# Six wide blocks through VectorE's squares and GpSimd's copies, and another order of the row blocks

### Which function is being tuned?

```python
def _L0_gnn_ref(x, evals, evecs, t):          # x 4096 x 128, evecs = adj, 4096 x 4096, all float32
    t_eff = jnp.clip(t[0], 1e-08, None)
    x_spec = jnp.einsum('nk,nc->kc', evecs, x)
    coefs = jnp.exp(-evals * t_eff)[:, None]
    out = jnp.einsum('nk,kc->nc', evecs, coefs * x_spec)
    return out
x = _layernorm(x + _L0_gnn_ref(x, evals, adj, t), axis=-1)
```

### What was edited?

Blocks 0 to 5 all go over VectorE's squares and the small copies; blocks 6 and 7 alone are still turned by TensorE. The squares of a block are made at units 50, 52, 55, 58, 61 and 64, and its y at 57, 59, 62, 65, 68 and 71, counted in the loops of VectorE and ScalarE. The copies land in four buffers (two of `landed`, two of `rows`) in place of two, the squares stand in three parts of `x_raw` that are used twice, and there is a semaphore for each landing buffer. In the second pass each block takes the row blocks in the order 0, 1, 2, 6, 3, 7, 4, 5, and the host lays out the matrix to match.

```diff
--- before.py
+++ after.py
@@ -31,7 +31,8 @@
 WARM = 8
 HALF = W // 2
 MOVED = 5
-EARLY = range(3, 6)
+EARLY = range(0, 6)
+K_ORDER = [0, 1, 2, 6, 3, 7, 4, 5]
 Q = 32
 BACK = 10
 EPS = 1e-5
@@ -101,7 +102,7 @@
         x_turned_loaded = sem("x_turned_loaded")
         added = sem("added")
         spectra_ready = sem("spectra_ready")
-        spectra_landed = [sem(f"spectra_landed{i}") for i in range(2)]
+        spectra_landed = [sem(f"spectra_landed{i}") for i in range(T)]
         moved_hi_ready = sem("moved_hi_ready")
         moved_lo_ready = sem("moved_lo_ready")
         squares_ready = sem("squares_ready")
@@ -216,19 +217,29 @@
 
         def early_squares(b):
 
-            return x_raw[:, (MOVED + b - EARLY.start) * W:(MOVED + b - EARLY.start + 1) * W]
-
-        def early_landed(b, m):
-
-            return landed[:, b % 2].rearrange("p (q m c) -> p m q c", m=T, c=Q)[:, m]
+            at = MOVED + (b - EARLY.start) % (BLOCKS - MOVED)
+            return x_raw[:, at * W:(at + 1) * W]
+
+        def early_landed(b):
+
+            i = (b - EARLY.start) % T
+            return landed[:, i] if i < 2 else rows[:, i - 2].rearrange("p m c -> p (m c)")
+
+        def early_tile(b, m):
+
+            return early_landed(b).rearrange("p (q m c) -> p m q c", m=T, c=Q)[:, m]
+
+        def spectra_copies(b):
+
+            return 16 * T * T * ((b - EARLY.start) // T + 1)
 
         def squares_due(u):
 
-            return [b for b in EARLY if HEAD + 2 + 2 * (b - EARLY.start) == u]
+            return [b for b in EARLY if HEAD + 2 + 14 * (b - EARLY.start) // 5 == u]
 
         def early_due(u):
 
-            return [b for b in EARLY if HEAD + 10 + 4 * (b - EARLY.start) == u]
+            return [b for b in EARLY if HEAD + 9 + 14 * (b - EARLY.start) // 5 == u]
 
         def due(u, lag):
 
@@ -334,11 +345,13 @@
 
             def round_moved_y(b):
 
-                act.wait_ge(spectra_landed[b % 2], 16 * T * T * ((b - EARLY.start) // 2 + 1))
+                act.wait_ge(spectra_landed[(b - EARLY.start) % T], spectra_copies(b))
+                if b == EARLY.start:
+                    act.wait_ge(coef_ready, 1)
                 for m in range(T):
                     k = b * T + m
                     y = nc.scalar.activation(y_hi[:, k * C:(k + 1) * C].rearrange("p (q c) -> p q c", c=Q),
-                                             early_landed(b, m), ACT.Copy, scale=coef[:, k:k + 1])
+                                             early_tile(b, m), ACT.Copy, scale=coef[:, k:k + 1])
                 y.then_inc(moved_hi_ready, 1)
 
             def norm_moved(g):
@@ -432,12 +445,13 @@
             def move_spectra(b):
 
                 pool.wait_ge(spectra_ready, b - EARLY.start + 1)
-                if b >= EARLY.start + 2:
-                    pool.wait_ge(moved_lo_ready, b - EARLY.start - 1)
+                if b >= EARLY.start + T:
+                    pool.wait_ge(moved_lo_ready, b - EARLY.start - T + 1)
                 for a in range(T):
                     for q in range(T):
-                        nc.gpsimd.dma_start(landed[a * Q:(a + 1) * Q, b % 2, q * C:(q + 1) * C],
-                                            early_squares(b)[q * Q:(q + 1) * Q, a * C:(a + 1) * C]).then_inc(spectra_landed[b % 2], 16)
+                        nc.gpsimd.dma_start(early_landed(b)[a * Q:(a + 1) * Q, q * C:(q + 1) * C],
+                                            early_squares(b)[q * Q:(q + 1) * Q, a * C:(a + 1) * C])\
+                            .then_inc(spectra_landed[(b - EARLY.start) % T], 16)
 
             for b in EARLY:
                 move_spectra(b)
@@ -476,6 +490,9 @@
 
                 dve.wait_ge(lo_used, HEAD)
                 dve.wait_ge(x_lo_ready, len(X_ENDS) - 1)
+                if b >= EARLY.start + BLOCKS - MOVED:
+                    sent = b - BLOCKS + MOVED
+                    dve.wait_ge(spectra_landed[(sent - EARLY.start) % T], spectra_copies(sent))
                 nc.vector.transpose(early_squares(b), ps_acc[:, b]).then_inc(spectra_ready, 1)
 
             def low_moved_y(b):
@@ -485,7 +502,7 @@
                     k = b * T + m
                     tile = slice(k * C, (k + 1) * C)
                     y = nc.vector.scalar_tensor_tensor(out=y_lo[:, tile].rearrange("p (q c) -> p q c", c=Q),
-                                                       in0=early_landed(b, m), scalar=coef[:, k:k + 1],
+                                                       in0=early_tile(b, m), scalar=coef[:, k:k + 1],
                                                        in1=y_hi[:, tile].bitcast(F32).rearrange("p (q c) -> p q c", c=Q),
                                                        op0=ALU.mult, op1=ALU.subtract)
                 y.then_inc(moved_lo_ready, 1)
@@ -703,7 +720,7 @@
                     pe.wait_ge(sums_ready, turns(b))
                 else:
                     pe.wait_ge(added, g - MOVED + 1)
-                if 1 <= b < BLOCKS or g == MOVED:
+                if b == BLOCKS - 1 or g == MOVED:
                     pe.wait_ge(y_lo_ready, turns(BLOCKS - 1) if g == MOVED else turns(b) - 1)
                 elif g > MOVED:
                     pe.wait_ge(normed, g - MOVED)
@@ -714,7 +731,7 @@
 
             def half_products(acc, side, part, i, h, start, stop):
 
-                u, k = UNITS - 1, TILES - T + i
+                u, k = UNITS - 1, K_ORDER[-1] * T + i
                 at = i * W + h * HALF
                 return nc.tensor.matmul(acc, side[:, k * C:(k + 1) * C], part[:, u % SPLIT, at:at + HALF],
                                         start=start, stop=stop, skip_group_check=h == 0)
@@ -753,9 +770,9 @@
             def hi_products(u, h):
                 pe.wait_ge(hi_ready, made(u, h))
                 for i in range(span(u, h).start // W, span(u, h).stop // W):
-                    acc, k, side_hi, side_lo = operands(u, i)
+                    acc, k, at, side_hi, side_lo = operands(u, i)
                     tile, part = slice(k * C, (k + 1) * C), a_hi[:, u % SPLIT, i * W:(i + 1) * W]
-                    nc.tensor.matmul(acc, side_hi[:, tile], part, start=k == 0, stop=False)
+                    nc.tensor.matmul(acc, side_hi[:, tile], part, start=at == 0, stop=False)
                     if u < HEAD and i == 0:
                         pe.wait_ge(x_lo_ready, x_piece(head(u, T - 1)[0]) + 1)
                     mm = nc.tensor.matmul(acc, side_lo[:, tile], part, start=False, stop=False)
@@ -765,9 +782,9 @@
             def lo_products(u, h):
                 pe.wait_ge(lo_ready, made(u, h))
                 for i in range(span(u, h).start // W, span(u, h).stop // W):
-                    acc, k, side_hi, _ = operands(u, i)
+                    acc, k, at, side_hi, _ = operands(u, i)
                     mm = nc.tensor.matmul(acc, side_hi[:, k * C:(k + 1) * C], a_lo[:, u % SPLIT, i * W:(i + 1) * W],
-                                          start=False, stop=k == TILES - 1 or u == UNITS - 2 and i == T - 1)
+                                          start=False, stop=at == TILES - 1 or u == UNITS - 2 and i == T - 1)
                 if h == steps(u) - 1:
                     mm.then_inc(lo_used, 1)
 
@@ -775,9 +792,10 @@
 
                 if u < HEAD:
                     k, b = head(u, i)
-                    return ps_acc[:, b], k, x_hi, x_lo
-                acc, k = ps_acc[:, bank(u // PER_BLOCK)], u % PER_BLOCK * T + i
-                return (acc, k, x_hi, x_lo) if u < PHASE else (acc, k, y_hi, y_lo)
+                    return ps_acc[:, b], k, k, x_hi, x_lo
+                acc, q = ps_acc[:, bank(u // PER_BLOCK)], u % PER_BLOCK
+                at = q * T + i
+                return (acc, at, at, x_hi, x_lo) if u < PHASE else (acc, K_ORDER[q] * T + i, at, y_hi, y_lo)
 
             def unit(u):
                 b, q = u // PER_BLOCK, u % PER_BLOCK
@@ -788,13 +806,16 @@
                     else:
                         pe.wait_ge(added, g - MOVED + 1)
                 elif q == 0 and b > WIDE:
-                    pe.wait_ge(sums_ready, turns(b - 2) if b >= BLOCKS else 1)
+                    if b >= BLOCKS:
+                        pe.wait_ge(sums_ready, turns(b - 2))
+                    else:
+                        pe.wait_ge(spectra_ready, 1)
                 if u < HEAD:
                     pe.wait_ge(x_hi_ready, x_piece(head(u, T - 1)[0]) + 1)
-                if b == BLOCKS and q in EARLY:
-                    pe.wait_ge(moved_lo_ready, q - EARLY.start + 1)
+                if b == BLOCKS and K_ORDER[q] in EARLY:
+                    pe.wait_ge(moved_lo_ready, K_ORDER[q] - EARLY.start + 1)
                 elif b == BLOCKS:
-                    pe.wait_ge(y_lo_ready, turns(q))
+                    pe.wait_ge(y_lo_ready, turns(K_ORDER[q]))
                 hi_products(u, 0)
                 for h in range(1, steps(u)):
                     hi_products(u, h)
@@ -839,7 +860,7 @@
         "x_turned": np.ascontiguousarray(x.T),
         "a_wide": np.concatenate(wide),
```

(2 more changed lines are left out.)

### Where does the old version spend its time?

How to read it: one execution, slowest core, us unless ns; L and a number is a source line. 1 busy time by engine, 2 the same in 40 slices (tenths; PEclk the granted TensorE clock), 3 DMA queues, 4 the chain that set the end, 5 groups by cost and what they waited for, 6 DMA issues and landing times.

```text
span 366.8 us, 4464 instructions
## 1 busy us (share of the span) xinstructions
PE 359.8 (98%) x1596; PEld 294.9 (80%) x1596; DVE 329.8 (90%) x318; ACT 276.7 (75%) x247; POOL 63.4 (17%) x134
## 2 busy tenths in 40 slices
PE   8899999999999999999999999999999999999995
PEld 6787788878888888888888888888888888888884
DVE  4898899899889987999989988999898998999994
ACT  5886778788687777897887776886967868688741
POOL 0000000000000005927000170703408062000000
PEclk9999999999999999999999999999999999999998
DMA  7999999999999999999999999999999999999910
GB/s 255 415 411 407 425 416 411 422 422 421 419 422 420 424 419 416 375 384 394 385 422 398 416 392 402 395 394 420 382 416 396 399 412 378 425 423 422 412 47 29
DMA packets 27445, 141.60 MB, mean 386 GB/s; under 512 B 4896, under 2 KB 7584, under 8 KB 12576
## 3 DMA queue, kind: packets, MB, share of 16 engines
q1 hardware_dynamic: 23184, 139.16, 94.0%
q0 software_dynamic: 4096, 2.11, 2.2%
q10 hardware_dynamic: 144, 0.07, 0.1%
HBM read 137.12 MB, written 2.10 MB: 380 GB/s over the span
## 4 chain that ended last, share of the span: by engine, by line
PE 90%; DMA 6%; SPq 1%; DVE 1%; ACT 1%; issue 0%; ACTq 0%
PE ps_acc L758 30%; PE ps_acc L769 30%; PE ps_acc L761 29%; DMA raw<-in_a_wide 6%; SPq L286 1%; PE ps_turn L712 1%; PE ps_acc L719 1%; ACT a_hi L315 1%; DVE a_lo L460 0%; DVE stat L566 0%; SPq L254 0%; DVE mean_var L613 0%; DVE sums L561 0%; ACT rows L382 0%; DVE centred L633 0%
## 5 line engine op out<-in xcount | busy, mean ns | idle before, releaser
L460 DVE TENSOR_TENSOR a_lo<-raw,a_hi 128x2048 fp32r<-128x2048 f32 (+2 forms) x168 | 292.7, 1778 | 27.3 <-ACT a_hi L315 25.6
L315 ACT ACTIVATE a_hi<-raw 128x2048 fp32r<-128x2048 f32 (+2 forms) x168 | 248.8, 1507 | 57.0 <-DMA raw<-in_a_wide 27.9
L758 PE MATMUL ps_acc<-a_hi,x_hi 128*128 128x512 f32 x256 | 101.3, 396 | 1.7 <-ACT a_hi L315 1.6
L761 PE MATMUL ps_acc<-a_hi,x_lo 128*128 128x512 f32 x256 | 100.0, 391 | 0.0
L758 PE MATMUL ps_acc<-a_hi,y_hi 128*128 128x512 f32 x252 | 98.3, 390 | 0.0
L761 PE MATMUL ps_acc<-a_hi,y_lo 128*128 128x512 f32 x252 | 98.1, 389 | 0.0
L769 PE MATMUL ps_acc<-a_lo,x_hi 128*128 128x512 f32 x256 | 70.2, 391 | 0.0
L769 PE MATMUL ps_acc<-a_lo,y_hi 128*128 128x512 f32 x252 | 67.5, 390 | 0.0
L758 PEld LDWEIGHTS ps_acc<-a_hi,x_hi 128*128 128x128 f32 x256 | 48.2, 188 | 14.8 <-ACT a_hi L315 3.3
L769 PEld LDWEIGHTS ps_acc<-a_lo,x_hi 128*128 128x128 f32 x256 | 47.8, 188 | 10.8 <-DVE a_lo L460 1.0
L761 PEld LDWEIGHTS ps_acc<-a_hi,x_lo 128*128 128x128 f32 x256 | 48.2, 188 | 9.8 <-DVE x_lo L452 0.3
(11 more groups left out here) (51 smaller groups left out, 74.1 us busy)
## 6 DMA issues: line engine op xcount, KB each, us to landing
raw<-in_a_rows SPq DMA_DIRECT2D x64, 1024.0 KB, 9.2
raw<-in_a_wide SPq DMA_DIRECT2D x36, 1024.0 KB, 12.3
raw<-in_a_cols SPq DMA_DIRECT2D x16, 1024.0 KB, 10.1
raw<-in_a_wide SPq DMA_DIRECT2D x22, 512.0 KB, 12.4
out<-rows SPq DMA_DIRECT2D x7, 256.0 KB, 9.2
landed<-sums POOLq DMA_DIRECT2D x80, 16.0 KB, 6.1
raw<-in_a_wide SPq DMA_DIRECT2D x4, 256.0 KB, 3.6
x_raw<-in_x SPq DMA_DIRECT2D x2, 512.0 KB, 12.8
```

Source lines behind the costliest of these rows:

```text
L315: nc.scalar.activation(a_hi[:, u % SPLIT, span(u, h)], raw[:, u % RAW, span(u, h)], ACT.Copy)\
L460: nc.vector.tensor_tensor(a_lo[:, u % SPLIT, span(u, h)], raw[:, u % RAW, span(u, h)], a_hi[:, u % SPLIT, span(u, h)].bitcast(F32), ALU.su ...
L758: nc.tensor.matmul(acc, side_hi[:, tile], part, start=k == 0, stop=False)
L761: mm = nc.tensor.matmul(acc, side_lo[:, tile], part, start=False, stop=False)
```

### How long did it take before?

| | |
|---|---|
| time, median of 3 (lowest, highest) | 369.41 us (369.34, 369.62) |
| the profiled execution: time, span | 368.91 us, 366.8 us |
| TensorE busy, share of the span | 98% |
| VectorE, ScalarE, GpSimd busy | 90%, 75%, 17% |
| chain that ended last: TensorE, transfers | 90%, 6% |
| software queue (the small copies) | 4096 packets, 2.11 MB, 2.2% of 16 engines' span |
| HBM read and written over the span | 380 GB/s |

### What happened to the run time?

Change in run time: +1.4%.

| | before | after |
|---|---|---|
| time, median of 6 (lowest, highest) | 369.51 us (369.25, 370.92) | 375.26 us (373.63, 375.68) |
| ratio, 95% interval | | 1.0139 (1.0114, 1.0164) |
| the profiled execution: time, span | 368.91, 366.8 us | 374.43, 372.6 us |
| TensorE, VectorE, ScalarE, GpSimd busy | 98, 90, 75, 17% | 97, 89, 74, 23% |
| chain that ended last: TensorE, transfers, GpSimd | 90, 6, 0% | 53, 17, 8% |

A forecast was written before the change was run, and what follows sets the result against it. TensorE was taken to bound the kernel where the change acts. The sum was 369.4 - 1.3 (three turns) + 0.1 = 368.2 us, range 367.7 to 369.4, with up to 0.4 us of new stalls allowed.

The forecast's parts named there:

- The step that loads follow TensorE and do not lead: 140 to 260 us: TensorE waits in no row and bounds the kernel; loads and VectorE follow; ScalarE's 13.3 us is for TensorE.
- The copies' price: 48 more small copies cost about 3 us of all transfer engines, by 2.2% of the page for 128.
- a rival outcome (370.2 us): Matrix loads fall behind by half the copies' 3 us beyond the 1.3 us gain; slower by over 0.2% had chance 0.09.
- The step that the sixth block is issued by 190 and lands by 197 us: GpSimd issues 8.0 us a block against 7.6 us of units; the sixth lands some 6 us ahead of its unit.
- Three turns fewer: Row blocks 0, 1 and 2 no longer transposed by TensorE: 3 x 0.44 = 1.3 us off the path.
- six transposes of 0.709 us: Units 50 to 71: VectorE owes 15.3 us against 9.2 us of room; up to 0.4 us of new stalls allowed.
- the new order: Order of the units adds no product to the path; it only gives the last copies time to land.

### Why was the prediction wrong?

The forecast was 368.2 us, 1.2 us faster than the 369.4 it started from; the kernel took 375.26 us, 5.75 us slower than the kernel before, run beside it. The step that failed: loads were taken to follow TensorE, and the price of 48 more copies was left out of the sum.

**The main cause: the transfer engines had no room for 96 copies within 60 to 70 us.** (The kernel before has 48 in this stretch.) With the copies left out and all else of the change in place the kernel took 369.01 us; with all copies back, but ScalarE waiting for none, 374.05 us; with those of three blocks, 369.14 us. Copies and loads share the engines. Without copies these moved 421 GB/s from 150 to 170 us, until the loads were fully ahead; with the copies 380 GB/s from 150 to 210 us, copies included. From 190 to 215 us a load landed in 11.9 us in place of 6.2, and the landing of a copy in the changed kernel went from 5.0 up to 15.7 us. The Trainium skill, DMA: Bandwidth & Descriptors, section Queues, rings and completion order, has a transfer engine take packets in turn from the queues that have work; by that rule copies and loads take turns on an engine, and the trace agrees, with these landings. An estimate from these numbers: 96 copies of 16 KB are 1.57 MB in about 69 us, or 23 GB/s, so 357 GB/s were left for the matrix; TensorE at a unit of 1.05 MB in 2.72 us uses 385 GB/s. The lack is 28 GB/s, over the 60 us of those stretches 1.7 MB, or 1.6 units, 4.4 us of TensorE's time; 5.0 us were measured between no copies and all. The loads had about 35 GB/s to spare when no copy ran (421 less 385), so by this estimate a gap of 20 us repaid most of what 48 copies had taken, and the kernel before had that gap: its rate went back to 422 GB/s once its 48 were through. The loss showed late, from 237 us on in the run without ScalarE's wait, because units loaded ahead hid it at first (ScalarE waited for a load at nearly every unit from 202.7 us on, TensorE did not) and the second pass, with its own copies and stores, left too little to win it back: all traffic together was 382 to 424 GB/s from 210 to 330 us. In the changed kernel itself VectorE's lag was 4.0 us at 234 us and 5.8 us at 323 us.

**The step that loads follow TensorE and do not lead.** It was drawn from the waits between 140 and 260 us, where TensorE waited for nothing and ScalarE, 13.3 us in all, for TensorE. The waits were read rightly, the conclusion was the first error. An engine that waits for nobody tells that the loads are in time, not that they have room. The profile of the kernel before, in 40 slices of 9.2 us:

```profile
GB/s 255 415 411 407 425 416 411 422 422 421 419 422 420 424 419 416 375 384 394 385 422 398 416 392 402 395 394 420 382 416 396 399 412 378 425 423 422 412 47 29
```

The transfers ran at 407 to 425 GB/s from 10 to 140 us and at 375 to 394 in the four slices with copies (147 to 183 us). In those a load landed in 9.1 us, and in 7.0 us between 190 and 215 us: the loads fell back beside the copies and caught up behind them.

**The copies' price.** The forecast took 3 us of all transfer engines for 48 more copies, from the queue's share of packet time, and put it into a rival outcome (370.2 us) and not into the sum, where it stood at nothing. By the fall from 421 to 380 GB/s plus the copies' own 23, the loads lost 64 GB/s for 23 GB/s of copies, 2.8 times their bytes: about 5 us for 48 copies (estimate: 0.79 MB x 2.8 at 421 GB/s). So the price was undersized as well as left out. Why a copy costs the loads 2.8 times its bytes no run shows.

**The step that the sixth block is issued by 190 and lands by 197 us.** It was worked out as GpSimd's issue, 8 us a block, plus a landing of 6 us. A block's issue took what was forecast (7.81 us for 16 copies), but GpSimd waited 4.9 and 1.8 us for the squares of the last two blocks and was through at 195.5 us, and from the second block on the landings fell behind the issue: the y of the second block waited until 168.5 us for copies that were all issued by 157.5, that of the third until 179.1, of the fourth until 188.4, of the sixth until 203.6. ScalarE stood 10.6 us for them, in program order ahead of the next unit, and TensorE ran dry (two of its units near 170 and 180 us began 4.1 and 4.0 us after the one before, in place of 2.7). This wait was not the main cause, for without it 374.05 us remain: it adds at most 1.2 us, which is not clear of the noise. But it decides where the time is lost and can make it worse: with the y of each block asked for as late as its unit allows, two waits of 4.7 and 6.9 us fell on one place, the granted clock dropped to 0.50 (a unit took 4.78 us in place of 2.72), the loads stopped too, and the kernel took 380.24 us.

**What held.** Three turns fewer go with a gain: without copies the kernel took 369.01 us, 0.8 us under the kernel before (ratio 0.9977, 0.9964 to 0.9989), where 1.3 was forecast for the turns. VectorE carried six transposes of 0.709 us and its y operations at 346 ns without a loss. The copies' loss is not a matter of packets: the same bytes in rows of 1 KB in place of 512 B took 373.76 us. The Trainium skill, DMA: Bandwidth & Descriptors, section Bandwidth, has the penalty of small descriptors for HBM only and not for copies within SBUF; the run agrees, for these two row lengths.

With five blocks moved in place of six, and the y of each asked for later, the kernel took 371.65 us (ratio 1.0064), so fewer copies in a row lose less. No run tried the six blocks spread over a longer stretch, the order of the row blocks alone, or the copies on another queue; what the new order by itself is worth stays open, but it was in place in the kernel without copies and cost nothing that shows.

### What carries over to other kernels?

Before work is moved from the busiest engine into small transfers, look at the GB/s of the slices in which such transfers already run and of the gaps between them: if the loads are at the top rate in the gaps, and land sooner behind them, the gaps are paying, and filling them costs time even though no engine waits for a load today. Price a copy by how far it lowers the loads' rate, and count its landing by the rate at which a row of copies in succession drains, not by a lone copy's landing. A run with the work kept and the transfers left out, and one with the transfers kept and the wait left out, tell traffic from wait in two runs.

### What did the runs show of the hardware?

- Sixteen copies of 32 x 128 within SBUF were issued in 7.8 us but, in a row of six sets beside a full stream of loads, drained at 11.4 us a set (68.3 us for six, with each y asked for late).
- 23 GB/s of such copies lowered the sum of all traffic from 421 to 380 GB/s.
- The loss had a threshold: none, three and six sets, with no wait of ScalarE, gave 369.01, 369.14 and 374.05 us.
- The same bytes in copies of 32 x 256 landed in 6.3 us (median) in place of 13.3 and 13.5, and cost the loads as much: 373.76 us.
- After a wait of 1.87 us, behind which another of 5.36 us came, TensorE's products followed each other at 0.43 us in place of 0.23 (granted clock 0.50, 1.2 GHz) for most of the one unit between the waits and for the whole one behind them, and at full rate again from 218.6 us on. Within the second wait the clock was back at 1.00 from 208 to 211 us.
